# Attention, gated recurrence and routed experts in one kernel: gates divided in the exponent, and new orders for the engines

### What is the reference?

```python
# x: 32 batches x 256 tokens x 256 features, float32
gate = sigmoid(silu(cond @ W1.T + b1) @ W2.T + b2)
# a Haar transform whose every level is scaled by the gate and transformed back, so
y = x + x * gate                                  # per batch and feature
# attention: 16 heads of 16 features, rotary tables on q, k, v and, negated, on the output
q, k, v = (rope(heads(y @ W.T + b)) for W, b in ((Wq, bq), (Wk, bk), (Wv, bv)))
o = rope(softmax(q @ k.T / 4) @ v, -table)
x1 = x + o @ Wo.T + bo
# gated recurrence along the tokens of x1
f = sigmoid(x1 @ W_f.T + b_f); i = sigmoid(x1 @ W_i.T + b_i)
gate_sum = f + i + 1e-8
forget_norm = f / gate_sum; input_norm = i / gate_sum
new_info = input_norm * (x1 @ W_h.T + b_h)
log_cumprod = cumsum(log(forget_norm + 1e-8))     # L; padded is L with a zero ahead of it
scaling = exp(L[last] - padded[:-1])
hidden = cumsum(scaling * new_info) + exp(L) * cond
# experts: 8 of them, two for each token by softmax of hidden @ gate_w
out = x1 + sum over e of combine[:, e] * ((silu(hidden @ Wg[e]) * (hidden @ Wu[e])) @ Wd[e])
```

### Which lines change?

The gates are no longer divided by their sum. Before, VectorE took the reciprocal of the sum in two pieces and GpSimd multiplied both gates by it. Now VectorE adds 1e-8 times the sum to the forget gate, ScalarE takes the logarithm of both that and the sum, and the scan over the tokens adds the first and subtracts the second. GpSimd adds the logarithm of the sum to the cumulated one, and the exponential of `scaling` is taken of that, which divides the input gate too. The stages of the pipeline, the order of the pieces on all engines, and the order in which products take the two banks are new; there is one stage more (`scat`). In the drain the products use the two job banks besides six others, the last rotary step runs on VectorE, and the low parts of the weights are made at other places. The forms of all other pieces stay.

```diff
@@ -56,15 +56,16 @@
 
 STAGE_NAMES = [
     "ld_x y",
-    "k q sk1 sq1 sk2 sq2 a_k a_q ck0 cq0 ck1 cq1 g_k g_q",
-    "st_k st_q ld_k0 ld_q ld_k1 v ms0 ms1 ms2 ms3 ms4 ms5 ms6 ms7 ms8 ms9 ms10 ms11 ms12 vlin rm0 rm1 rm2 rm3 "
-    "rm4 rm5 rm6 rm7 rm8 rm9 rm10 rm11 g_v",
-    "ld_mx ms13 ms14 ms15 mt st0 st1 st2 pv0 st3 st4 st5 st6 pv1 st7 rm12 rm13 rm14 rm15 mxs mxr exp0 exp1 "
-    "exp2 ov0 exp3 exp4 exp5 ov1",
-    "ld_res pv2 pv3 tr0 tr1 aro wo norm0 norm1 resid exp6 ov2 exp7 ov3 a_at g_o",
-    "i f h x1 gsum gsum1 gsum2 info cum a_i a_f ln a_x1 gates",
-    "st_x1 hid lg hm hs hf lgc top dec a_hid",
-    "rank ranks places aex scat"]
+    "st_k st_q k q sk1 sq1 sk2 sq2 a_k a_q ck0 cq0 ck1 cq1 g_k g_q",
+    "ld_k0 ld_q ld_k1 v ms0 ms1 ms2 ms3 ms4 ms5 ms6 ms7 ms8 ms9 ms10 ms11 ms12 ms13 ms14 vlin rm0 rm1 rm2 rm3 "
+    "rm4 rm5 rm6 rm7 rm8 rm9 rm10 rm11 rm12 g_v",
+    "ld_mx ms15 mt st0 st1 st2 st3 pv0 st4 pv1 st5 st6 st7 pv2 rm13 rm14 rm15 mxs mxr exp0 exp1 exp2 exp3 ov0 "
+    "ov1 exp4 exp5 exp6 exp7",
+    "ld_res pv3 tr0 tr1 aro wo i f norm0 norm1 resid ov2 ov3 a_at g_o",
+    "h x1 gsum gsum1 info cum hm hs a_i a_f ln a_x1 dec gates",
+    "st_x1 hid lg hf lgc top a_hid",
+    "rank ranks places aex",
+    "scat"]
 STAGES = {name: stage for stage, names in enumerate(STAGE_NAMES) for name in names.split()}
 DEPTH = max(STAGES.values())
 STEPS = NB + DEPTH
@@ -79,8 +80,8 @@
 DRAIN = NB - 1 + 4
 
 
-JOBS = ["pv2", "i", "f", "k", "mt", None, "v", "q", "pv3", "rank", "tr0", "tr1", "h", "pv0", "hid", "lg",
-        "aro", "x1", "pv1", "wo"]
+JOBS = ["k", "q", "v", "pv3", "mt", "tr0", "tr1", "rank", "h", "hid", None, "pv0", "pv1", "aro", "lg", "x1",
+        "wo", "pv2", "i", "f"]
 
 
...
@@ -656,12 +669,11 @@
                         pool.wait_ge(v_k.sem, v_k.of(b.back(1)))
                     rope_by_feature(k_lin[:], k_rope, g_k, b)
 
-            def normal_gates(d):
+            def with_total(d):
                 if d.there:
 
-                    pool.wait_ge(v_rc.sem, v_rc.of(d))
-                    pool.tensor_tensor(fg[:], fg[:], rc[:], ALU.mult)
-                    pool.tensor_tensor(ig[:], ig[:], rc[:], ALU.mult).then_inc(g_gate.sem, 1)
+                    pool.wait_ge(v_cum.sem, v_cum.of(d))
+                    pool.tensor_tensor(gate_total[:], lc[:, :, 0:NT], gate_total[:], ALU.add).then_inc(g_gate.sem, 1)
 
...
             def drain():
-                normal_gates(last(1))
-                rope_outputs(last(0))
+                scatter(last(4))
                 scatter(last(3))
+                with_total(last(1))
                 scatter(last(2))
-                normal_gates(last(0))
                 scatter(last(1))
                 scatter(last(0))
 
             drain()
-
 
...
 
-                    act.wait_ge(g_gate.sem, g_gate.of(d))
+                    act.wait_ge(v_raised.sem, v_raised.of(d))
 
                     if d.has(1):
                         act.wait_ge(v_cum.sem, v_cum.of(d.back(1)))
-                    act.activation(lr[:], fg[:], ACT.Ln, bias=eps_sb[:, 0:1]).then_inc(a_ln.sem, 1)
+                    act.activation(lr[:], fg[:], ACT.Ln)
+                    act.activation(gate_total[:], gate_total[:], ACT.Ln).then_inc(a_ln.sem, 1)
 
             def decays(d):
                 if d.there:
 
-                    act.wait_ge(v_cum.sem, v_cum.of(d))
+                    act.wait_ge(g_gate.sem, g_gate.of(d))
 
                     if d.has(1):
                         act.wait_ge(v_hid.sem, v_hid.of(d.back(1)))
                     for k in range(2):
-                        act.activation(scaling[:, k], lc[:, k, 0:NT], ACT.Exp, scale=-1.0, bias=lc[:, k, NT:NT + 1])
+                        act.activation(scaling[:, k], gate_total[:, k], ACT.Exp, scale=-1.0, bias=lc[:, k, NT:NT + 1])
...
                     if d.has(1):
-                        v.wait_ge(g_gate.sem, g_gate.of(d.back(1)))
-                    v.scalar_tensor_tensor(out=rc[:], in0=fg[:], scalar=EPS, in1=ig[:],
-                                                           op0=ALU.add, op1=ALU.add).then_inc(v_sum.sem, 1)
-
-            def reciprocal(d, k):
+                        v.wait_ge(a_dec.sem, a_dec.of(d.back(1)))
+                    v.scalar_tensor_tensor(out=gate_total[:], in0=fg[:], scalar=EPS, in1=ig[:],
+                                           op0=ALU.add, op1=ALU.add).then_inc(v_sum.sem, 1)
+
+            def raised_forget(d):
                 if d.there:
                     v.wait_ge(v_sum.sem, v_sum.of(d))
-                    v.reciprocal(rc[:, k], rc[:, k]).then_inc(v_rc.sem, 1)
+                    v.scalar_tensor_tensor(out=fg[:], in0=gate_total[:], scalar=EPS, in1=fg[:],
+                                           op0=ALU.mult, op1=ALU.add).then_inc(v_raised.sem, 1)
 
...
                     for k in range(2):
-                        last = v.tensor_tensor_scan(lc[:, k, 1:NT + 1], ones_row[:], lr[:, k], 0.0, ALU.mult, ALU.add)
+                        last = v.tensor_tensor_scan(lc[:, k, 1:NT + 1], lr[:, k], gate_total[:, k], 0.0, ALU.add, ALU.subtract)
                     last.then_inc(v_cum.sem, 1)
...
@@ -1251,85 +1260,99 @@
 
             def step(s):
                 n = s.batch
+                row_max(n("rm13"), 13)
+                add_decayed(n("hf"))
+                row_max(n("rm14"), 14)
+                row_max(n("rm15"), 15)
+                gate_sum(n("gsum"))
+                split_maxima(n("mxs"))
+                raised_forget(n("gsum1"))
+                take_values(n("vlin"))
+                row_max(n("rm0"), 0)
+                max_rows(n("mxr"))
+                row_max(n("rm1"), 1)
+                row_max(n("rm2"), 2)
+                row_max(n("rm3"), 3)
+                normalise(n("norm0"), 0)
+                normalise(n("norm1"), 1)
+                row_max(n("rm4"), 4)
+                take_ranks(n("ranks"))
+                row_max(n("rm5"), 5)
+                first_rest(n("sk1"), k_rope, k_split, k_rest, a_k0, v_k1)
+                row_max(n("rm6"), 6)
+                new_info(n("info"))
+                places(n("places"))
+                row_max(n("rm7"), 7)
+                first_rest(n("sq1"), q_rope, q_split, q_rest, a_q0, v_q1)
+                row_max(n("rm8"), 8)
+                last_rest(n("sk2"), k_rest, k_split, a_k1, v_k)
+                cumulate(n("cum"))
+                row_max(n("rm9"), 9)
+                take_logits(n("lgc"))
+                last_rest(n("sq2"), q_rest, q_split, a_q1, v_q)
+                row_max(n("rm10"), 10)
+                row_max(n("rm11"), 11)
+                residual(n("resid"))
                 row_max(n("rm12"), 12)
-                row_max(n("rm13"), 13)
+                top_two(n("top"))
                 scaled_info(n("hm"))
                 cumulate_info(n("hs"))
-                row_max(n("rm14"), 14)
-                row_max(n("rm15"), 15)
-                split_maxima(n("mxs"))
-                add_decayed(n("hf"))
-                gate_sum(n("gsum"))
-                max_rows(n("mxr"))
-                reciprocal(n("gsum1"), 0)
-                reciprocal(n("gsum2"), 1)
-                take_values(n("vlin"))
-                row_max(n("rm0"), 0)
-                row_max(n("rm1"), 1)
-                row_max(n("rm2"), 2)
-                take_ranks(n("ranks"))
-                row_max(n("rm3"), 3)
-                row_max(n("rm4"), 4)
-                normalise(n("norm0"), 0)
-                row_max(n("rm5"), 5)
-                normalise(n("norm1"), 1)
-                row_max(n("rm6"), 6)
-                first_rest(n("sk1"), k_rope, k_split, k_rest, a_k0, v_k1)
-                new_info(n("info"))
-                row_max(n("rm7"), 7)
-                row_max(n("rm8"), 8)
-                first_rest(n("sq1"), q_rope, q_split, q_rest, a_q0, v_q1)
-                places(n("places"))
-                last_rest(n("sk2"), k_rest, k_split, a_k1, v_k)
-                take_logits(n("lgc"))
...
 
             all_steps(v, step, [(steps, V_STEPS * UNROLL)], DRAIN)
 
+            def last_rope_outputs():
+                c = last(0)
+                v.wait_ge(v_tr.sem, v_tr.of(c))
+                v.wait_ge(g_v.sem, g_v.of(c))
+                v.wait_ge(g_o.sem, g_o.of(c.back(1)))
+                flat = o_norm[:].rearrange("p c f -> p (c f)")
+                tt(t1[:], flat, ro[:, 0], ALU.mult).then_inc(v_steps, 1)
+                tt(t2[:], flat, ro[:, 1], ALU.mult).then_inc(v_steps, 1)
+                v.wait_ge(v_steps, steps.up(2))
+                v.wait_ge(pe["aro"].sem, pe["aro"].of(c.back(1)))
+                to = o_rope[:].rearrange("p c (h a i) -> p (c h) a i", h=NH, a=2)
+                t1v, t2v = (t[:].rearrange("p (g i a) -> p g i a", i=HALF, a=2) for t in (t1, t2))
+                tt(to[:, :, 0], t1v[:, :, :, 0], t1v[:, :, :, 1], ALU.add).then_inc(v_steps, 1)
+                v.wait_ge(v_steps, steps.up(1))
```

(178 more changed lines are left out.)

46 lines of the change are left out of this document (16 added, 30 removed).

### What does the profiler show before the change?

How to read it: one execution, slowest core, us unless ns; L and a number is a source line. 1 busy time by engine, 2 the same in 40 slices (tenths; PEclk the granted TensorE clock), 3 DMA queues, 4 the chain that set the end, 5 groups by cost and what they waited for, 6 DMA issues and landing times.

```text
span 1751.0 us, 38901 instructions
## 1 busy us (share of the span) xinstructions
PE 1585.5 (91%) x10530; PEld 1249.5 (71%) x10531; DVE 1426.1 (81%) x2915; ACT 1157.7 (66%) x1947; POOL 964.4 (55%) x844
## 2 busy tenths in 40 slices
PE   3889999999999999999998845999999999999997
PEld 3467776767676777677676634888888888888886
DVE  3678999999999999999999686777777777777775
ACT  2467787878787878888887772555555555555554
POOL 3475887777777878787876451333333333333333
PEclk8799999999999999999999876999999999999998
DMA  5455444444434353535354233333333333333332
GB/s 166 118 145 140 132 142 116 132 124 120 127 114 135 108 141 106 149 106 148 107 146 147 98 116 99 57 58 54 58 53 55 56 56 56 56 56 56 56 56 34
DMA packets 144485, 174.83 MB, mean 100 GB/s; under 512 B 18096, under 2 KB 128944, under 8 KB 139440
## 3 DMA queue, kind: packets, MB, share of 16 engines
q1 hardware_dynamic: 118128, 137.94, 28.3%
q0 software_dynamic: 25728, 35.67, 11.7%
q10 hardware_dynamic: 576, 0.56, 0.1%
HBM read 102.98 MB, written 70.59 MB: 99 GB/s over the span
## 4 chain that ended last, share of the span: by engine, by line
PE 55%; DVE 21%; issue 8%; ACT 3%; DMA 1%; DVEq 1%; POOL 0%; POOLq 0%; ACTq 0%; SPq 0%
PE ps_st L1690 11%; PE ps_st L1715 11%; PE ps_job L1727 7%; DVE mx L1060 6%; PE ps_job L1452 5%; PE ps_job L1731 4%; PE ps_sm L1706 3%; PE ps_job L1480 3%; PE ps_job L1539 3%; DVE mid_mem L1030 3%; DVE mid_mem L1185 2%; PE ps_sm L1517 2%; PE ps_st L1498 2%; PE ps_sm L1699 2%; DVE stage_mem L1030 2%
## 5 line engine op out<-in xcount | busy, mean ns | idle before, releaser
L747 POOL DMA_INDIRECT out_rows<-ysb,xb x136 | 212.0, 1559 | 472.4 <-DVE ysb L1397 412.9
L1060 DVE TENSOR_REDUCE mx<-ps_sm 128x2 f32<-128x512 f32 x512 | 335.7, 683 | 31.8 <-PE ps_sm L1517 31.3
L999 ACT CAST wd_parts<-wd_all 128x1024 fp32r x136 | 142.6, 1048 | 289.6 <-PE ps_job L1731 289.4
L1030 DVE TENSOR_TENSOR wd_parts<-wd_all,wd_parts 128x1024 fp32r<-128x1024 f32 x136 | 166.7, 1226 | 183.8 <-ACT wd_parts L999 183.4
L787 ACT ACTIVATE att_mem<-ps_st 128x1024 f32<-128x1024 f32 x256 | 264.3, 1034 | 3.1 <-PE ps_st L1498 2.1
L1715 PE MATMUL ps_st<-wu_high,xb_T 128*128 x544 | 203.8, 415 | 0.0
L1690 PE MATMUL ps_st<-wg_high,xb_T 128*128 x544 | 194.0, 397 | 6.2 <-issue 4.9
L1517 PE MATMUL ps_sm<-scores_mem 96*128 96x256 bf16 x1024 | 187.5, 280 | 11.9 <-DVE mx L1060 6.9
L630 POOL TENSOR_TENSOR mid_mem<-stage_mem 128x512 f32<-128x512 f32 x64 | 86.1, 1345 | 166.8 <-ACT stage_mem L774 166.5
L1452 PE MATMUL ps_job<-mid_mem 128*128 128x256 f32 x736 | 177.1, 383 | 0.0
L706 POOL DMA_INDIRECT sorted_rows<-hrow,slots x128 | 128.9, 1007 | 82.0 <-DVE slots L1250 42.8
(11 more groups left out here) (206 smaller groups left out, 3840.6 us busy)
## 6 DMA issues: line engine op xcount, KB each, us to landing
scores_mem<-k_parts SPq DMA_DIRECT2D x384, 64.0 KB, 2.4
xb<-sorted_rows SPq DMA_DIRECT2D x136, 136.0 KB, 2.1
k_parts<-stage_mem SPq DMA_DIRECT2D x32, 384.0 KB
q_parts<-stage_mem SPq DMA_DIRECT2D x32, 384.0 KB
scores_mem<-q_parts SPq DMA_DIRECT2D x32, 384.0 KB, 5.0
stage_mem<-in_xT SPq DMA_DIRECT2D x32, 256.0 KB, 2.8
scores_mem<-q_parts SPq DMA_DIRECT2D x32, 256.0 KB, 5.4
mid_mem<-in_xT SPq DMA_DIRECT2D x32, 256.0 KB, 2.7
```

Source lines behind the costliest of these rows:

```text
L747: pool.indirect_dma_start(out=out, out_offset=bass.IndirectOffsetOnAxis(ap=xb[:, n.par, ROW_ID:ROW_ID + 1].bitcast(U32), axis=0), in_=ysb[ ...
L999: act.copy(wd_parts[:, :, 0], wd_all[:, bass.ds(column, 2 * FF)].rearrange("p (k d) -> p k d", k=4)).then_inc(f_wh.sem, 1)
L1030: return v.tensor_tensor(o, a, b, op)
L1060: v.tensor_reduce(mx[:, :, h], ps_sm[h % 2][:], AX.X, ALU.max).then_inc(v_max.sem, 1)
```

### How fast was the old version?

| | |
|---|---|
| time, median of 3 (lowest, highest) | 1752.5 us (1746.14, 1755.05) |
| profiled execution: time, span | 1752.91 us, 1751.0 us |
| busy: TensorE / VectorE / ScalarE / GpSimd | 1585.5 / 1426.1 / 1157.7 / 964.4 us |
| same, share of the span | 91% / 81% / 66% / 55% |
| mean granted TensorE clock | 0.967 |
| 600 to 800 us: TensorE, VectorE, ScalarE, GpSimd busy | 186.88, 193.12, 163.36, 157.38 us |
| 1200 to 1740 us (experts): the same | 533.86, 382.87, 296.21, 172.99 us |

### What was predicted before the run?

The prediction took VectorE to bound the pipelined step, with TensorE the limit after its relief. It summed 40 us (pipeline) + 7 (drain) - 3 (start of the experts) = 44 us less, 1709 us, between 1684 and 1738 us.

### Faster or slower?

Run time went down by 2.4%.

The kernel after takes 1708.22 us (median of 4, 1707.11 to 1713.21) against 1750.24 us for the kernel before beside it: ratio 0.976, 95% interval 0.973 to 0.980. The profiled execution spans 1705.1 us against 1751.0 us, 45.9 us less.

The account below looks back on a forecast made before the run.

Parts of the forecast that it names:

- the pipeline: Steps ahead of the expert stage: period falls from 29.9 to 28.6 us, 40 us less over about 31 steps.
- the drain: Last batches before the experts: a reciprocal pair (3.37 us) and several low-part subtractions leave the chain, 7 us less.
- VectorE sets the period: Pipelined step ahead of the experts: VectorE, busy 28.8 us of 29.9 us, is the limit, against TensorE's 27.9 us.
- The row on which the prediction leaned: Pipelined step: TensorE's longest wait, 1.5 us a step, for the row of maxima VectorE writes just ahead of its reciprocals.
- where TensorE waits, it waits for VectorE: Pipelined step: TensorE's waits are for VectorE, the longest 19.5 us in 400 us, or 1.5 us a step.
- 0.7 us a step for TensorE's waits: Pipelined step after the change: in-order queues leave some TensorE waits, so 28.6 us with 27.9 us of work.
- The start of the experts: After the first transposed block: the first up product waits for three low-part subtractions instead of one, about 3 us more.
- The slower side: Pipelined step: TensorE's new order waits some 2.5 us; period 30.4 us, time about 1765 us; chance of slower 0.06.
- the changed work of GpSimd and ScalarE: GpSimd loses one of two products and ScalarE gains a logarithm; neither is the limit, so both count for nothing.

### Why the prediction had the time right, and its cause wrong

The time was forecast as 1709 us and measured as 1708 us. Two terms of the sum were wrong in opposite directions, by 10 us too much for the pipeline and by 13 us too little for the drain. That they cancelled is luck.

**The period: right way, wrong cause, too large.** The prediction said that VectorE, with 28.8 us of work in a step of 29.9 us, sets the period, and that taking 2.6 us from it would leave TensorE as the limit at 28.6 us, for 40 us in all. Measured are a period of 28.95 us against 29.80 us, and 29.8 us saved up to the last batch's copy of its row of maxima. The step that failed is "VectorE sets the period" by its amount of work. With 2.7 us of useless reciprocals a step put back on VectorE, in the new order and with nobody waiting for them, it was busy 395 of 400 us and the period stayed 28.94 us. The kernel took 1717.63 us, so VectorE's relief was worth some 9 us of the 42, nearly all of it in the last batches and the drain, where 40 us had been forecast for the steps. What the change took from VectorE turned into idle time: it waits 2.4 us a step for TensorE's value product, at the place where the reciprocals had stood. The row on which the prediction leaned pointed the same way: the copy for which TensorE waited 1.5 us stood ahead of the reciprocals. And "where TensorE waits, it waits for VectorE" left out 0.56 us a step for ScalarE's exponentials. (VectorE's busy time in the 400 us was 386.2 us, not 385.8 us, which changes nothing.)

**The main cause of the gain in the pipeline is where the pieces stand, for the arithmetic that they belong to, not less work on VectorE.** The table has the period and the time of the four combinations that were run. The two mixed ones were run in two placements each: the logarithm of the sum added on GpSimd or on VectorE, and the old logarithm behind the second exponential or ahead of the first:

| | old order | new order |
|---|---|---|
| reciprocals | 29.80 us a step, 1750 us | 32.8 and 34.1 us a step, 1832 and 1858 us |
| logarithms | 30.9 and 33.4 us a step, 1774 and 1841 us | 28.95 us a step, 1708 us |

With the logarithms put into the old order alone, VectorE was relieved as planned and the kernel was slower by 1.5%: ScalarE waited 2.25 us a step for the new piece on GpSimd. With the old division in the new order it was slower by 4.6% or more. In the placements tried, neither part alone made the kernel faster; other placements of a mixed kernel were not tried, so a better one is not excluded. In three of the four mixed kernels a part of the loss is TensorE's granted clock, 0.94 to 0.97 between 400 and 800 us against 1.00 in the others; TensorE's work took 29.0 to 30.3 us a step there instead of 27.7 or 27.8 us.

TensorE's work and what it stands idle make up the period before and after: 27.8 and 2.0 us, then 27.7 and 1.25 us. In the old order it lost 1.5 us a step in a round trip: the value product takes the bank that VectorE has to empty by the copy of the row of maxima, and VectorE did 1.5 us of the recurrence first. In the new order that product comes ahead of the maxima's transpose, and this wait is gone. That this is what shortened the period is read from the traces. Not run was the kernel before with only this copy moved ahead of the recurrence, nor one that relieves VectorE in the old order without a new link; so how far VectorE's load also held the old order stays open. It was idle 1.0 us of the 29.80 us there.

**What was left of the period.** The prediction counted 0.7 us a step for TensorE's waits; they and the gaps were 1.25 us (28.95 less 27.7 us of work). 0.87 us was one wait for a row maximum that stood, in VectorE's queue, behind the piece for `new_info` and the six small ones that compute the rows' places. With that maximum alone moved ahead of them the kernel took 1697.07 us, the wait was 0.31 us and the period 28.43 us. So TensorE is close to the limit, and this part of the rest is again a matter of order. Three pieces of VectorE ahead of that maximum were also slow beside GpSimd, 1.60, 0.56 and 0.65 us where they take 0.68, 0.18 and 0.18 us elsewhere; what that adds to the wait was not run.

**The drain: under-sized.** The prediction put 7 us on it, for reciprocals and low parts that leave it. Measured are 20.5 us from the last batch's copy of its maxima to the first expert block. The arithmetic alone, in the old drain, brought 5.7 us; taking three low parts out of it 2.1 us, from one execution and hardly more than this part varied between two kernels with the same drain lists (1.7 us). Some 13 us are left to the rest: the new order, in which stages of the last batches come earlier, eight banks instead of six, and the rotary step and the last addition of the logarithm on VectorE. The last scattered rows also landed 4.16 us after their issue, against 7.45 us before, by the chains of the two traces. How those 13 us divide was not run.

**The start of the experts: right in kind, 1.4 us short.** The prediction expected about 3 us of loss, as three low parts of 2.28 us now stand ahead of the first up product. TensorE waited 3.44 us there and the part to the end was 4.4 us longer; with all but one of these three low parts made ahead of the first block again the wait was gone and this part took 678.2 us, as in the kernel before.

**The slower side did not occur in the kernel after, but it is real.** The prediction's worst case was a new order in which TensorE waits some 2.5 us in each step. The two kernels with the old division in the new order show it: in the one of 1832 us TensorE waited 1.3 us a step for row maxima and 1.2 us for the third exponential. The two with the logarithms in the old order, at 1774 and 1841 us, show that a new link or a collision in an unchanged order does the same. The prediction counted the changed work of GpSimd and ScalarE for nothing, which holds for its amount and not for its place.

### What carries over to other kernels?

An engine that is busy 97% of a loop need not set its period; here it was busy 90% and then 99% of steps of the same length. Before counting its relief as gain, ask which wait of the others the relief shortens, and test it by putting idle work back. When pieces are moved or replaced in a hand-made order, count the new links (who waits for the piece, and what stands behind it in that queue), and treat arithmetic and order as one change. A small VectorE piece with two operands in SBUF, ahead of one that TensorE waits for, is a risk wherever GpSimd may be at work beside it.

### What did the runs show of the hardware that was not expected?

VectorE's instructions with two SBUF operands stretch beside GpSimd's: the 128x512 subtraction for the rest of k takes 0.68 us alone and 1.60 us beside GpSimd's products in the kernel after, the scans over two rows 1.27 us alone and 2.17 us beside GpSimd in the kernel before, and a 128x16 addition 0.17 us and 3.00 us. The row maxima, which read PSUM, kept 0.66 to 0.69 us in every kernel. The Trainium skill, page "SBUF — State Buffer", section "Who interferes with whom", says that a VectorE instruction with two SBUF inputs contends with a GpSimd instruction that reads SBUF and that the loser fully blocks. The traces agree for the subtraction: it started 0.22 us behind a GpSimd product and ended 0.56 us behind that product's end. The 128x16 addition waited longer than for one instruction: recorded as started 0.47 us ahead of the first of two GpSimd products (1.27 and 1.26 us), it ended 0.04 us behind the second. With the logarithms in the old order, the kernel in which such a stretched piece stood ahead of an awaited row maximum in every step took 1841 us, 67 us more than the one with the added piece on GpSimd, and TensorE waited 2.8 us a step behind it.
